# Attention layer on one core: loads in pieces, sums divided per head, a loop body twice as long

## The diff under test

- A head's q and k come in 12 loads and its v in 4 smaller ones in place of one. Each waits for a later count of finished key blocks: q and k over the head's first superslot, v over its second.
- The division moves from the output phase into attention: after a head's sums are stored, GpSimd's queue loads its denominators, VectorE inverts them, and GpSimd's queue stores the reciprocals, loads them again spread over the rows, loads the sums, multiplies and stores `attn_d`.
- The loop's body holds eight superslots (`PER = 2 * PERH`) in place of four.
- The output phase loads the divided sums with one transfer a group, has four buffers for them and for the base, is written out without a loop, and stores from GpSimd's queue.

```diff
+DIVIDE_AT = 14
@@ attention_phase
+        den = sb("den", [P, S // P], F32)
+        rden = sb("rden", [P, S // P], F32)
+        recs = sb("recs", [P, GT], F32)
+        whole = sb("whole", [P, GT], F32)
...
+        V_LOADS = 4
+        QK_EVERY, V_EVERY = 3, 5
-        PER = 2 * RING
-        LAST = HEADS // RING - 1
+        PERH = 4
+        PER = 2 * PERH
+        LAST = HEADS // PERH - 1
...
+            def load(n, par, piece):
+                w, rest = divmod(QK_LOADS - 1 - piece, QK_LOADS // 2)
+                grp, term = divmod(rest, 3)
+                dst, hl = ((qr, (0, 1, 0)), (kr, (0, 0, 1)))[w]
+                r0 = 64 * grp + HD * term
+                sp.dma_start(dst[par][r0:r0 + HD, :].bitcast(F32), c.parts_d[w, hl[term], bass.ds(n * HD, HD), :]).then_inc(qk_loaded, DMA)
+
+            def load_v(n, par, piece):
+                kbs = KB // V_LOADS
+                sp.dma_start(vst[par][:, piece * kbs:(piece + 1) * kbs, 0:HD],
+                             c.v_d[bass.ds((n // H) * S + piece * kbs * P, kbs * P), bass.ds((n % H) * HD, HD)].rearrange("(t p) d -> p t d", p=P)
+                             ).then_inc(v_loaded, DMA)
...
                     if hf == 0 and not ending:
                         wait_alone(sp, st_full, s * SLOTS + 1, passed)
-                        load(n + 1, 1 - par)
                         wait_alone(sp, pv_done, s * KB + PV_PRE, passed)
-                        load_v(n + 1, 1 - par)
+                        for piece in range(QK_LOADS):
+                            wait_alone(sp, pv_done, s * KB + PV_PRE + 1 + QK_EVERY * piece // 2, passed)
+                            load(n + 1, 1 - par, piece)
...
                     sums(s, n, hf)
+                    if hf == 0 and not ending:
+                        for piece in range(V_LOADS):
+                            wait_alone(sp, pv_done, (s + 1) * KB + PV_PRE + V_EVERY * (piece + 1), passed)
+                            load_v(n + 1, 1 - par, piece)
...
+            def divide(n):
+                wait_alone(pool, sums_stored, ((n + 1) * 2 * SUM_STORES + 1) * DMA, passed)
+                nc.gpsimd.dma_start(den[:, :], c.den_d[bass.ds(n, 1), :].rearrange("o (p f) -> (o p) f", p=P)).then_inc(den_in, DMA)
+                wait_alone(pool, den_inverted, n + 1, passed)
+                nc.gpsimd.dma_start(c.rden_d[bass.ds(n, 1), :].rearrange("o (p f) -> (o p) f", p=P), rden[:, :]).then_inc(rden_stored, DMA)
+                nc.gpsimd.dma_start(whole[:, :], c.sums_d[bass.ds(n * HD, HD), :].rearrange("r (x t) -> r x t", t=GT)).then_inc(parts_in, DMA)
+                wait_alone(pool, rden_stored, (n + 1) * DMA, passed)
+                nc.gpsimd.dma_start(recs[:, :], c.rden_d[bass.ds(n, 1), :].rearrange("o (x t) -> o x t", t=GT).broadcast_to([HD, S // GT, GT])).then_inc(parts_in, DMA)
+                wait_alone(pool, parts_in, (n + 1) * 2 * DMA, passed)
+                nc.gpsimd.tensor_tensor(whole[:, :], whole[:, :], recs[:, :], ALU.mult).then_inc(divided, 1)
+                wait_alone(pool, divided, n + 1, passed)
+                nc.gpsimd.dma_start(c.attn_d[bass.ds(n * HD, HD), :].rearrange("r (x t) -> r x t", t=GT), whole[:, :]).then_inc(attn_stored, DMA)
+                wait_alone(pool, attn_stored, (n + 1) * DMA, passed)
+
+            with pool.Fori(0, HEADS) as n:
+                divide(n)
...
+            def inverted(n):
+                dve.wait_ge(den_in, (n + 1) * DMA)
+                if not isinstance(n, int) or n:
+                    dve.wait_ge(rden_stored, n * DMA)
+                nc.vector.reciprocal(rden[:, :], den[:, :]).then_inc(den_inverted, 1)
...
+                        if kb == DIVIDE_AT and q % 2 == 0 and not (first and q == 0):
+                            inverted(PERH * i + q // 2 - 1)
@@ output_phase
+        DEEP = 4
...
         def _(sp):
+            for g in range(NG):
+                i, b, c0 = g % DEEP, g // GPB, (g % GPB) * GT
+                if g >= DEEP:
+                    sp.wait_ge(low_ready, (g - DEEP + 1) * KC)
+                sp.dma_start(attn[i][:, :, :], c.attn_d[b * D:(b + 1) * D, c0:c0 + GT].rearrange("(k p) t -> p k t", p=P)).then_inc(attn_in[i], DMA)
+                if g >= DEEP:
+                    sp.wait_ge(stored[i], (g // DEEP) * DMA)
+                sp.dma_start(base[i][:, :, :], tokens_of(c.base_d, g)).then_inc(base_in[i], DMA)
...
         def _(pool):
+            for g in range(NG):
+                pool.wait_ge(sum_ready, g + 1)
+                nc.gpsimd.dma_start(tokens_of(a["out"], g), base[g % DEEP][:, :, :]).then_inc(stored[g % DEEP], DMA)
```

More of the change, by code:

```diff
@@ L606, in attention_phase @@
         sums_stored = sem("sums_stored")
+        den_in = sem("den_in")
+        den_inverted = sem("den_inverted")
+        rden_stored = sem("rden_stored")
+        parts_in = sem("sums_and_reciprocals_in")
+        divided = sem("divided")
+        attn_stored = sem("attn_stored")
         passed = sem("passed_a")
         QK_LOADS = 2 * 3 * 2
+        V_LOADS = 4
+        QK_EVERY, V_EVERY = 3, 5
         ROW_MOVES = 4
         SUM_STORES = 2 * QSUB
-        PER = 2 * RING
-        LAST = HEADS // RING - 1
+        PERH = 4
+        PER = 2 * PERH
+        LAST = HEADS // PERH - 1
         READ_PRE, PV_PRE, SC_PRE = STB, PRING // QSUB, 2
@@ L658, in _ @@
             sp.wait_ge(ones_set, 2)
-            load(0, 0)
+            for piece in range(QK_LOADS):
+                load(0, 0, piece)
             sp.wait_ge(v_cols, 4)
-            load_v(0, 0)
+            for piece in range(V_LOADS):
+                load_v(0, 0, piece)
             wait_alone(sp, st_read, READ_PRE + 1, passed)
@@ L666, in body @@
                 for q in range(PER):
-                    s, n, par, hf = PER * i + q, RING * i + q // 2, q // 2, q % 2
-                    ending = last and q // 2 == RING - 1
+                    s, n, par, hf = PER * i + q, PERH * i + q // 2, q // 2 % RING, q % 2
+                    ending = last and q // 2 == PERH - 1
                     if hf == 0 and not ending:
                         wait_alone(sp, st_full, s * SLOTS + 1, passed)
-                        load(n + 1, 1 - par)
                         wait_alone(sp, pv_done, s * KB + PV_PRE, passed)
-                        load_v(n + 1, 1 - par)
+                        for piece in range(QK_LOADS):
+                            wait_alone(sp, pv_done, s * KB + PV_PRE + 1 + QK_EVERY * piece // 2, passed)
+                            load(n + 1, 1 - par, piece)
                     if not (ending and hf):
@@ L753, in body @@
                                 if half and hf == 0:
-                                    pe.wait_ge(v_loaded, (n + 1) * DMA)
+                                    pe.wait_ge(v_loaded, (n + 1) * V_LOADS * DMA)
                             else:
@@ L850, in body @@
                                 low_part(s + 1)
+                        if kb == DIVIDE_AT and q % 2 == 0 and not (first and q == 0):
+                            inverted(PERH * i + q // 2 - 1)
             rolled(dve, body)
+            inverted(HEADS - 1)
 def output_phase(nc, a, c):
@@ L858, in output_phase @@
         sb, pb, sem = tools(nc, ctx)
[L859 to L864, removed]
+        DEEP = 4
+        base = [sb(f"o_base{i}", [P, TPG, D], F32) for i in range(DEEP)]
+        attn = [sb(f"attn{i}", [P, KC, GT], F32) for i in range(DEEP)]
         attT = [[sb(f"attT{i}{hl}", [P, KC, GT], F32R) for hl in range(2)] for i in range(2)]
         ob = [[pb(f"ob{i}{k}", [P, 2, D], F32) for k in range(2)] for i in range(2)]
[L867 to L874, removed]
+        base_in = [sem(f"base_in{i}") for i in range(DEEP)]
+        attn_in = [sem(f"attn_in{i}") for i in range(DEEP)]
+        stored = [sem(f"stored{i}") for i in range(DEEP)]
         high_ready = sem("attT_high_ready")
@@ L878, in output_phase @@
         sum_ready = sem("sum_ready")
-        SUM_LOADS = KC + H
         block = ctx.enter_context(nc.Block())
         def tokens_of(dram, g):
[L883 to L892, removed]
+            return dram[g * GT:(g + 1) * GT, :].rearrange("(t p) d -> p t d", p=P)
@@ L926, in _ @@
+            for i in range(DEEP):
+                sp.wait_ge(stored[i], (NG // DEEP) * DMA)
         @block.gpsimd
         def _(pool):
[L928 to L934, removed]
@@ L936, in _ @@
-            rolled(pool, body)
+            for g in range(NG):
+                pool.wait_ge(sum_ready, g + 1)
+                nc.gpsimd.dma_start(tokens_of(a["out"], g), base[g % DEEP][:, :, :]).then_inc(stored[g % DEEP], DMA)
         @block.tensor
         def _(pe):
-            def body(g, par, first, last):
-                pe.wait_ge(low_ready, g * KC + KC)
-                pe.wait_ge(sum_ready, g + 1)
+            for g in range(NG):
+                pe.wait_ge(low_ready, (g + 1) * KC)
+                if g >= 2:
+                    pe.wait_ge(sum_ready, g - 1)
@@ L943, in body @@
                 for t in range(TPG):
```

(37 more changed lines are left out.)

## What the kernel has to compute

```python
x = hidden_states                                   # (2, 4096, 256) f32
xn = layernorm(x)
q, k, v = (heads of xn @ W.T + b for W, b in q, k, v)   # 16 heads of 16
probs = softmax(q * 16 ** -0.5 @ k.T)               # per batch and head, 4096 x 4096
attn = (probs @ v) @ Wo.T + bo
ffn = sum over 8 experts of routed weight * ((silu(xn @ Wg) * (xn @ Wu)) @ Wd)
return x + attn + ffn
```

## The kernel as it stood

| | before |
|---|---|
| time, median of 3 runs (lowest to highest) | 7455.96 us (7396.34 to 7465.76) |
| profiled execution: own time, span | 7403.4 us, 7401.6 us |
| PE busy | 6831.7 us (92%) |
| DVE busy | 5743.0 us (78%) |
| ACT busy | 4988.7 us (67%) |
| POOL busy | 423.5 us (6%) |
| mean granted TensorE clock | 0.919 of full speed |
| packets of the DMA queues "instruction" (q8, q14) | 522 and 294, 10.96 MB |

### Its profile

The page is one execution under the profiler, slowest core; times in us unless marked ns, Lnnn a source line. Parts: engine busy times, 40 slices in busy tenths (PEclk is TensorE's granted clock), DMA queues, the critical chain, the costliest instruction groups (busy, mean ns, idle before and its releaser), DMA issues. The chain is left out here.

```text
span 7401.6 us, 159847 instructions
## 1 busy us (share of the span) xinstructions
PE 6831.7 (92%) x57168; PEld 3216.6 (43%) x57168; DVE 5743.0 (78%) x6069; ACT 4988.7 (67%) x9109; POOL 423.5 (6%) x367
## 2 busy tenths in 40 slices
PE   7999999699999999999999999999999999999932
PEld 6888888433333333333333333333333333333322
DVE  4544555499989899988898999989889899889611
ACT  3333333168878788877787888878778788778810
POOL 2222322100000000000000000000000000000001
PEclk9999999789989999998898999999889899899965
DMA  2111111111212211111111111122111111111023
GB/s 84 46 46 48 43 41 49 27 21 22 28 21 29 29 22 22 22 22 22 23 22 22 22 22 22 24 31 29 22 22 23 22 22 22 22 22 23 3 88 100
DMA packets 243392, 232.05 MB, mean 31 GB/s; under 512 B 154512, under 2 KB 206992, under 8 KB 236432
## 3 DMA queue, kind: packets, MB, share of 16 engines
q1 hardware_dynamic: 242576, 221.09, 17.9%
HBM read 150.74 MB, written 68.16 MB: 30 GB/s over the span
## 5 line engine op out<-in xcount | busy, mean ns | idle before, releaser
L810 DVE TENSOR_REDUCE mx<-sc 128x1 f32<-128x1024 f32 x4096 | 5007.9, 1224 | 565.8 <-PE sc L699 537.6
L793 ACT ACTIVATE pr<-st 128x512 f32<-128x512 f32 x8192 | 4448.3, 595 | 1046.4 <-PE st L708 763.4
L721 PE MATMUL pv<-pr,vst 128*32 128x256 f32 x32768 | 2761.6, 410 | 14.7 <-ACT oT L780 13.3
L708 PE MATMUL st<-qr,kr 50*128 50x512 f32 x8192 | 2143.9, 518 | 98.8 <-issue 77.4
L699 PE MATMUL sc<-kr,qr 48*128 48x512 f32 x8192 | 1731.4, 417 | 135.2 <-issue 67.9
L708 PEld LDWEIGHTS st<-qr,kr 50*128 50x128 f32 x8192 | 795.3, 190 | 1908.0 <-ACT pr L793 1799.9
L721 PEld LDWEIGHTS pv<-pr,vst 128*32 128x32 f32 x32768 | 661.3, 110 | 1667.1 <-issue 996.1
L699 PEld LDWEIGHTS sc<-kr,qr 48*128 48x128 f32 x8192 | 831.6, 200 | 107.7 <-DVE mx L810 67.3
L393 ACT ACTIVATE gated<-gate 128x512 f32<-128x512 f32 x256 | 152.0, 598 | 637.2 <-PE up L72 637.0
L561 DVE TENSOR_TENSOR hraw<-gated,up 128x512 f32<-128x512 f32 x256 | 173.4, 686 | 431.8 <-ACT gated L393 428.9
L72 PE MATMUL gate<-xT,experts 128*128 128x512 f32 x1536 | 410.5, 404 | 11.3 <-issue 11.3
(11 more groups left out here) (93 smaller groups left out, 1370.2 us busy)
## 6 DMA issues: line engine op xcount, KB each, us to landing
qr<-parts_d SPq DMA_DIRECT2D x192, 256.0 KB, 8.7
kr<-parts_d SPq DMA_DIRECT2D x192, 256.0 KB, 19.5
parts_d<-part SPq DMA_DIRECT2D x64, 512.0 KB, 3.0
x_in<-in_L_attn_hidden_states SPq DMA_DIRECT2D x16, 512.0 KB, 4.5
v_d<-v_sb SPq DMA_DIRECT2D x32, 256.0 KB, 2.1
base_d<-base SPq DMA_DIRECT2D x16, 512.0 KB, 3.2
vst<-v_d SPq DMA_DIRECT2D x32, 256.0 KB, 25.3
sums_d<-oT SPq DMA_DIRECT2D x256, 32.0 KB
```

The lines of the kernel that those rows point to most:

```text
L708: nc.tensor.matmul(st[(x + grp) % STB][:, :], kr[par][r0:r0 + ROWSM, kb * P:(kb + 1) * P], qr[par][r0:r0 + ROWSM, q0:q0 + GT], start=True, ...
L721: last = nc.tensor.matmul(pv[VC * j:VC * (j + 1), cols], vst[par][:, kb, :], pr[:, (QSUB * kb + j) % PRING, cols], start=(kb == 0 and half ...
L793: nc.scalar.activation(pr[:, (QSUB * kb + j) % PRING, :], st[x % STB][:, :], ACT.Exp).then_inc(st_read, 1)
L810: nc.vector.reduce_max(mx[par][:, u // MAXU, u % MAXU:u % MAXU + 1], sc[u % 2][:, :], AX.X).then_inc(sc_read, 1)
```

## A guess before measuring

The prediction took TensorE to set attention's pace, and TensorE or the DMA to bound the output phase. From about 7430 us it took 350 for attention and 205 for output: 6875 us, range 6690 to 7120.

## Measured

The edit saved 8.9% of the run time.

The changed kernel takes 6779.14 us, median of four runs (6771.31 to 6791.15), where the kernel before took 7458.19 us beside it (7396.34 to 7465.76). The ratio is 0.9107, with an interval of 0.9057 to 0.9158. The profiled executions are 6780.65 us (span 6779.1) after and 7403.4 us (span 7401.6) before. That is 622 us between the two spans, less than the 679 us between the medians, because the profiled execution of before was a short one.

The account below looks back on a forecast made before the run.

Parts of the forecast that it names:

- The mechanism: In attention, while the next head's loads fill the DMA engines, TensorE idles about 6 us, then runs at half clock.
- Both main terms: The two savings forecast: 350 us in the attention phase and 205 us in the output phase.
- 350 us for all of attention: Attention phase: spread loads and the longer loop body together win back 350 of some 550 us.
- an undisturbed run: Attention without disturbance: 64 superslots at about 78 us, about 4990 us; the phase took some 550 us more.
- TensorE alone set the pace: Attention phase: TensorE sets the pace, busy for 5361 of 5541 us, VectorE for 4919.
- the halved turns: Attention's loop: a body of eight superslots halves the turns, seven stay; no size of its own within the 350 us.
- The small packets of v: Attention's loads: v pieces keep the same small packets, one reason not to expect all 550 us back; no own size.
- The output phase: After attention: single loads for attn and base, four buffers deep, take 344 us to some 135, 205 saved.
- a bound of 5.1 us: Output phase: the time TensorE needs for a group; a group was forecast at 6 to 7 us.
- The first fill: Start of the output phase: about 30 us, within the some 135 us forecast for the phase.
- The way to the other side: Attention: every piece and Pool transfer starves TensorE, 32 us lost a head, not 17; about 7700 us; slower: chance 0.02.
- The start: Time of the kernel before the change, from which the savings are subtracted: about 7430 us.

## Afterwards

### Why the prediction was right

The forecast was 6875 us with a range of 6690 to 7120; 6779 us was measured. The mechanism was right as far as it went: loads in a row make TensorE idle, and half clock follows. What is late it did not name; the runs showed that it is TensorE's own instructions. Both main terms were taken somewhat too small.

**Main cause, attention.** Before the change a head's 12 loads of q and k (256 KB each) and its load of v were issued in a row, and TensorE's instruction packets came late: with q and k put back into one burst in the changed kernel, it took 7034 us in place of 6779, TensorE idled 4.7 us where 24 us had passed between two 16 KB instruction packets (12.8 us is usual), and its clock stood at 1.2 GHz for 481 us in place of 92. The spread loads alone, put into the kernel before, took 330 us off (ratio 0.9544, 0.9499 to 0.9588). The forecast had taken 350 us for all of attention; attention lost 385 us.

The forecast set these 350 us against some 550 us over an undisturbed run. Idle time and low clock together were worth 423 us of those (146 us idle, and 0.41 of 676 us, as TensorE does 0.41 less work at half clock); the rest is due to neither, and some 110 us of it, over the same undisturbed run, stand in the changed kernel too. It also let TensorE alone set the pace; at full clock VectorE is busy for 21.8 of 22 us as well.

The Trainium skill, "Runtime: NRT & Kernel Launch", section "Instruction fetch mechanics", says that an engine's instructions are streamed in blocks of 16 KiB by a DMA queue of their own, that crossing a block is mostly hidden, and that a taken branch forces a fetch where its target is not among the blocks at hand. The 16 KB packets are in the trace, and so is an idle time of 2.7 to 3.1 us at each of the five jumps back of the loop; "mostly hidden" does not hold here while loads are waiting: 4.7 us idle at one block, and in the attention of the kernel before some 110 us of idle time away from the jumps, of 146 us.

**The longer body.** The forecast let the halved turns share in the 350 us without a price, and counted seven that stay; five jumps back stay. With a loop body of four superslots put back alone the kernel took 6856 us, so the longer body gives about 77 us (57 us by the profiled spans): 13 idle times of some 3 us, one at each jump back of the loop, become 5.

**The small packets of v.** The forecast kept part of the gain back because v's packets stay small. That reason failed: with v in one load of 4096 packets at the head's start the kernel took 38 us more, in one run, with no more idle times, and with 0.008 us more from one maximum of VectorE to the next all through attention, not at the load. It was the loads of q and k waiting in a row, not the number of v's packets.

**The output phase.** The forecast took 344 down to 135 us, 205 off; it fell to 107 us, 237 off. (344 less 135 is 209; the forecast wrote 205.) A group was put at 6 to 7 us, over a bound of 5.1 us, and ran at 5.0: four buffers let the transfers overlap to a DMA share of 0.88 (306 GB/s). The bound itself was a little high, as TensorE, most of the time at full clock, needed 54 us in place of 81, 3.4 us a group. The first fill (the last head's division, 27 us until the first group) was as forecast. That the output phase accounts for this part is shown by the kernel with spread loads alone, whose output phase stayed at 343 us; which of its changes does how much (one load a group, four buffers, division elsewhere, no loop) was not tried apart.

**The way to the other side** (each piece and each of GpSimd's transfers starves TensorE a little, 7700 us) did not come. In stretches with pieces and GpSimd's transfers TensorE keeps 216 to 218 matmuls in 22 us, and no idle time over 2 us of the changed kernel lies at loads. The division costs VectorE 32 x 0.34 us, 11 us in all, and attention no time that can be seen: with the same spread loads and a body of four superslots it took 5214 us with the division and 5227 us without.

**The sum.** 7430 - 350 - 205 = 6875. The start was 28 us low against the 7458 us measured beside the changed kernel, attention 35 us and output 32 us too small a gain by the profiled spans: 6875 + 28 - 35 - 32 = 6836. The other 57 us lie between the 7401.6 us of the profiled execution of before, which the terms were read from, and its median.

### What to carry to other kernels

An engine that streams a long program needs DMA for its instructions too: where it idles with nothing to wait for in the profile, look at what SyncE issued in a row just before, and space those loads by the engine's own progress. Price such an idle time by the low clock that follows it, not by its length: here half a burst cost far less idle time but three quarters of the low-clock time. A serial phase at the end with a DMA share of 0.3 and one load a few hundred ns after another is worth merging and buffering until the share or an engine fills.

### What the runs showed of the hardware that was not expected

- The clock's loss hardly depends on the idle time's length. In the kernel before, half clock lasted 41 us after an idle time of 2.6 us and 7 us after one of 5.6 us. With q and k in one burst 99 us of idle time went with 481 us at 1.2 GHz, in two bursts 47 us with 372 us. In the kernel before, the 37 low stretches last from 3 to 48 us.
- At half clock TensorE does 128 matmuls in 22 us, at full clock 217, so the doubled clock gives 1.7 times the work here; at full clock VectorE, with 1.224 us for a maximum that begins every 1.227 us (median), has no time left either.
- Twelve loads of 256 KB in one queue delayed the 16 KB packets of another queue by some 10 us, though these are a small part of the traffic (0.5% of the engines' time). The Trainium skill, "DMA: Bandwidth & Descriptors", section "Queues, rings and completion order", says that each DMA engine takes turns between its queues packet by packet, a packet there being some 9 to 17 descriptors. By that an instruction packet waits for one packet of the loads; how many of the 16 KB transfers in the trace (2.0 us each in the burst) make up one, the trace does not tell, so no run here bears the rule out or refutes it. The interval between instruction packets grew from 12.8 to 24 us. When the packet was asked for is not in the trace, so where it waited stays open.
